# The running sum of the first expert layer goes from VectorE to GpSimd

### Which function is being tuned?

```python
logits = jnp.einsum('btd,de->bte', x, Wg) + bg
scores = jax.nn.softmax(logits, axis=-1)
topk_vals, topk_idx = jax.lax.top_k(scores, K)
w = jnp.sum(jax.nn.one_hot(topk_idx, E, dtype=x.dtype) * topk_vals[..., None], axis=-2)
out = jnp.zeros_like(x)
for e in range(E):
    h = jax.nn.gelu(jnp.einsum('btd,df->btf', x, W1[e]) + b1[e], approximate=False)
    y = jnp.einsum('btf,fd->btd', h, W2[e]) + b2[e]
    out = out + y * w[..., e, None]
```

### What does the change do?

The addition to `acc` is issued by GpSimd, two experts behind its splits; VectorE keeps the multiplication, and waits ahead of it until the sum before it has freed `tmp`.

```diff
             @block.gpsimd
...
+                def summed(e, half):
+                    n = 2 * e + half
+                    g.wait_ge(y_used, n + 1)
+                    g.wait_ge(sum_in, n + 2)
+                    g.tensor_tensor(halves(half), halves(half), wide(tmp), ALU.add).then_inc(sum_in, 1)
+
                 for e in range(EXPERTS):
...
                     split(s, e // 2 * 2 + 2, w2[s][:, :, :].rearrange("f c d -> f (c d)"), w2h[s], w2l[s])
+                    if e >= 2:
+                        for half in range(2):
+                            summed(e - 2, half)
+                for e in (EXPERTS - 2, EXPERTS - 1):
+                    for half in range(2):
+                        summed(e, half)
...
             @block.vector
...
                     v.wait_ge(y_ps, n + 1)
+                    v.wait_ge(sum_in, n + 2)
                     v.tensor_tensor(wide(tmp), wide(PS[:, 4 + 2 * (e % 2) + half, 0:HALF_TOK]),
                                     GB[e % 2][:, 8 * half:8 * half + 8, :], ALU.mult).then_inc(y_used, 1)
-                    v.wait_ge(y_used, n + 1)
-                    v.tensor_tensor(halves(half), halves(half), wide(tmp), ALU.add).then_inc(sum_in, 1)
-                    v.wait_ge(sum_in, n + 3)
```

More of the change, by code:

```diff
@@ L686, in first_experts @@
             group = lambda e, half, c: 2 * FCHUNKS * e + FCHUNKS * half + c
+            halves = lambda half: acc[:, 8 * half:8 * half + 8, 0:TOK]
+            wide = lambda a: a.rearrange("p (b q) -> p b q", q=TOK)
             @block.sync
@@ L880, in _ @@
                 v.sem_inc(g_ready, 1)
-                halves = lambda half: acc[:, 8 * half:8 * half + 8, 0:TOK]
-                wide = lambda a: a.rearrange("p (b q) -> p b q", q=TOK)
                 def low(i):
```

### What does the profiler show before the change?

The page is one execution under the profiler, slowest core; times in us unless marked ns, Lnnn a source line. Parts: engine busy times, 40 slices in busy tenths (PEclk is TensorE's granted clock), DMA queues, the critical chain, the costliest instruction groups (busy, mean ns, idle before and its releaser), DMA issues. The chain is left out here.

```text
span 535.1 us, 10311 instructions; the slowest of 8 cores (526.4 to 535.1 us)
## 1 busy us (share of the span) xinstructions
PE 471.6 (88%) x4009; PEld 404.0 (75%) x4009; DVE 369.3 (69%) x902; ACT 258.5 (48%) x489; POOL 100.1 (19%) x132
## 2 busy tenths in 40 slices
PE   4988999997899789999887986899999987899884
PEld 4786889997789267779774886789999876677884
DVE  4349699984466977863584975688887474878346
ACT  2338778883312255551254860476654241555342
POOL 3025335410002200000312203144110233000010
PEclk9999999999899879999989997999999997999998
DMA  4032379999620369994021001367000353340000
GB/s 100 14 81 80 112 215 223 250 254 249 119 55 2 114 232 207 209 163 126 0 80 36 2 1 57 74 175 226 1 1 1 88 116 76 73 104 2 2 2 6
DMA packets 59887, 52.57 MB, mean 98 GB/s; under 512 B 8996, under 2 KB 53294, under 8 KB 59838
## 3 DMA queue, kind: packets, MB, share of 16 engines
q1 hardware_dynamic: 59306, 51.64, 39.9%
q10 hardware_dynamic: 532, 0.26, 0.2%
HBM read 47.04 MB, written 0.09 MB: 88 GB/s over the span
## 5 line engine op out<-in xcount | busy, mean ns | idle before, releaser
L115 PE MATMUL PS<-all_ident 128*128 128x128 f32 x722 | 96.2, 289 | 13.6 <-PEq L245 6.4
L115 PEld LDWEIGHTS PS<-all_ident 128*128 128x128 f32 x722 | 91.1, 203 | 15.9 <-issue 15.1
L887 DVE TENSOR_TENSOR l0f_hl<-l_P,l0f_hh 128x448 fp32r<-128x448 f32 x64 | 46.4, 774 | 6.4 <-ACT l0f_hh L830 5.7
L822 ACT ACTIVATE l_P<-PS,l_P 128x448 f32<-128x448 f32 x64 | 40.3, 641 | 13.0 <-PE PS L756 13.0
L1985 ACT CAST l2att_PT<-PS 125x512 fp32r<-125x512 f32 x42 | 21.9, 594 | 29.6 <-PE PS L1917 29.6
L2796 DVE TENSOR_REDUCE l3att_parts<-PS 112x1 f32<-112x500 f32 x48 | 30.2, 671 | 6.6 <-PE PS L2562 6.1
L830 ACT CAST l0f_hh<-l_P 128x448 fp32r<-128x448 f32 x64 | 34.6, 570 | 0.0
L2025 DVE TENSOR_REDUCE l2att_neg<-PS 128x1 f32<-128x1500 f32 x14 | 24.1, 1719 | 10.1 <-PE PS L1910 10.1
L1181 ACT ACTIVATE l_P<-l_P,l1c_small 128x500 f32<-128x500 f32 x24 | 16.8, 702 | 27.5 <-DVE l1c_small L1231 27.5
L2031 DVE TENSOR_TENSOR l2att_PT<-PS,l2att_PT 125x512 fp32r<-125x512 f32 x42 | 26.3, 680 | 2.4 <-ACT l2att_PT L1985 2.4
L754 PE MATMUL PS<-l_cTs 128*128 128x448 f32 x64 | 23.7, 370 | 1.9 <-ACT l_P L822 1.7
(11 more groups left out here) (599 smaller groups left out, 1181.9 us busy)
## 6 DMA issues: line engine op xcount, KB each, us to landing
all_stock<-in_ctxT SPq DMA_DIRECT2D x12, 750.0 KB, 7.6
l0f_w<-in_L_ffn_W SPq DMA_DIRECT2D x16, 256.0 KB, 4.1
all_stock<-in_L_ffn_w SPq DMA_DIRECT2D x16, 256.0 KB
l_spare<-in_ctx SPq DMA_DIRECT2D x6, 672.0 KB
l0f_GB<-l0f_gates SPq DMA_DIRECT2D x8, 448.0 KB, 7.6
l_cT<-in_ctxT SPq DMA_DIRECT2D x4, 750.0 KB, 7.7
l_W<-in_ctx SPq DMA_DIRECT2D x4, 672.0 KB
l_QC<-in_ctxT SPq DMA_DIRECT2D x2, 750.0 KB, 9.5
```

Source lines behind the costliest of these rows:

```text
L115: pe.matmul(self.PS[:, bank, 0:128], self.ident[:, :], self.ident[:, :], start=True, stop=True)
L822: act.activation(hf[i % RING], PS[:, c, 0:HALF_TOK], ACT.Gelu, bias=b1[:, e, c:c + 1]).then_inc(h_in, 1)
L887: v.tensor_tensor(hl[:, half, c, :], hf[i % RING], hh[:, half, c, :], ALU.subtract).then_inc(hl_in, 1)
```

### How long did it take before?

| | before |
|---|---|
| device time, median of 3 runs | 536.36 us (534.77 to 539.74) |
| profiled execution: span of the slowest core | 535.1 us |
| spans of the 8 cores | 526.4 to 535.1 us |
| busy over the whole span: TensorE, VectorE, ScalarE, GpSimd | 471.6, 369.3, 258.5, 100.1 us |
| remainders `hl`, VectorE, x64 | 46.4 us busy, mean 774 ns |
| gelu, ScalarE, x64 | 40.3 us busy, mean 641 ns |
| high parts `hh`, ScalarE, x64 | 34.6 us busy, mean 570 ns |

### Did it help?

Change in run time: +1.2%.

The kernel after takes 543.26 us (median of 4 runs, 541.45 to 545.22), beside 536.9 us before (4 runs, 534.77 to 539.74): the ratio is 1.0122, 95% interval 1.0077 to 1.0168. It is slower by 6.4 us. The profiled execution of after took 545.2 us by its own time; its slowest core has a span of 543.5 us. Some executions of every kernel here show a lower granted clock on one die and take longer; times and ratios leave them out.

The account below looks back on a forecast made before the run. The prediction took TensorE to set the pace, with steady rounds unaffected. It added 0.5 us at 70 to 80 us and 0.5 us at the end: 536.4 + 1.0 = 537.4 us, range 534.8 to 540.2 with eight chances in ten.

Parts of the forecast that it names:

- TensorE sets the pace: Between about 60 and 130 us TensorE was taken to decide the time; VectorE busy for 9.86 of 10 us.
- 1.2 us of relief an expert: Sixteen additions leaving VectorE, at 0.62 us alone and 1.75 beside GpSimd's work, were to free some 1.2 us per expert.
- the second multiply 3.3 us behind the outputs: In steady state, VectorE's second-half multiply was to wait for GpSimd's W2 split (0.75 + 1.42 us) and sum (1.1 us).
- the remainders' delay of 1.0 to 1.5 us: Remainders after the second multiply come this much later; TensorE, wanting them some 7.3 us after the outputs, should not notice.
- The way to a slower kernel that the prediction named: A 1.5 us hand-over showing in each of six periods: 9 us with contention, 545 us; slower by over 1% given 0.07.
- The term of 0.5 us at 70 to 80 us: First two experts' sums run one after another, W1 of expert 3 is split behind them: 0.5 us added.
- The 0.5 us at the end: Last multiply waits for TensorE, and the last sum costs 1.1 instead of 0.62 us: another 0.5 us.

### Why was the prediction wrong?

The main cause of the measured outcome, 6.4 us, is that the second half's multiply now waits for the one product buffer `tmp` behind GpSimd's split of W2 and its sum, 4.2 us behind the outputs, while the remainders behind it are slowed by GpSimd's work, from 5.94 to 8.44 us per expert. Both stand in one loop: outputs, split and sum (4.24 us), multiply (0.54), four remainders (4.63), and TensorE's last outputs matmuls with the hand-over (1.15). It takes 10.56 us, where TensorE's own work for an expert takes 9.76, so TensorE loses 0.8 us each time it waits for the last remainder.

Most of the cost then reached the end through SyncE's queue: the load of the last gates, with the loads for later layers in order behind it, waits for a multiply that came 7.1 us later (109.3 to 116.4 us, mean of the cores), and the stage ends when the last of these is issued (134.5 to 138.2 us). With the keys of two sequences loaded ahead of the wait for the gates' buffer the kernel took 538.85 us, 4.4 us less than the changed kernel, with TensorE no faster over the stage.

Both parts of the loop were tried alone. With a second product buffer, so without the wait, and with the sums still on GpSimd, the kernel took 1.0005 times the time before, and the round, the time of one expert on VectorE, was 9.76 us again. With a wait for the split added to the kernel before, and nothing more on GpSimd, the round was 9.65 us and the ratio 1.0018 (0.9992 to 1.0044). The slow remainders can cost without the wait, though, when VectorE's own work grows past 9.76 us: with sixteen idle additions on GpSimd in the kernel before it grew to 11.69 us and the kernel took 545.31 us; with the first sum ahead of the split it was 10.29 us and the kernel took 542.27 us.

Point by point:

- The prediction said that TensorE sets the pace and VectorE is nearly full. That was right, and it was the warning: on core 1 VectorE has 9.5 us of work in a round of 9.76.
- It credited VectorE with 1.2 us of relief an expert. An expert has two additions, and by the 0.62 and 1.75 us that it quotes they are 2.37 us, so the sum was halved. But the slower remainders took 2.50 us back. The prediction saw GpSimd stretch an addition from 0.62 to 1.75 us and did not charge the same to 64 remainders, which also read two operands from SBUF. They went from 774 to 981 ns in the mean.
- It put the second multiply 3.3 us behind the outputs; it came 4.2 us behind, as the sum began 2.7 us after the start of the split and took 1.42, not 2.2 and 1.1.
- It held the remainders' delay of 1.0 to 1.5 us against some 7.3 us until TensorE wants them, and put the steady rounds at no cost. This is the step that failed. It timed the start of the remainders, at their old duration; TensorE ran out at the fourth. The four took 4.7 us where they had taken 3.6, and were done 9.4 us behind the outputs; TensorE had then been idle for 0.54 us by the trace and lost 0.8 us in the round, in three rounds of core 1.
- It left out the loads, at no cost and without a reason. The multiply frees the gates' buffer, and SyncE issues in order, so 6.9 us of lateness on core 1 passed to the loads behind it. With only the gates' load held back, and the engines as before, the kernel took 1.0045 (1.0019 to 1.0070) times as long, some 2.4 us.
- The way to a slower kernel that the prediction named, a hand-over that shows in each period because the remainders meet a longer occupied GpSimd, at 545 us, has the right mechanism on the engines; it was given a chance of 0.07 for over 1%, and the measured ratio is 1.22% up. That its time is so near is in part luck: it came from 1.5 us in each of six periods, where TensorE lost 0.8 us in three, and it had no loads in it.
- The term of 0.5 us at 70 to 80 us was about right: TensorE lost some 0.7 us more between 60 and 80 us. The 0.5 us at the end did not decide anything: the stage ends with SyncE, 7.6 us after TensorE went idle in the profile after.

What is open: in the profiled executions the next stage starts 3.7 us later in the mean, and the kernel is 6.4 us slower. Further time appears behind the stage, among it about 2 us in the attention of the third layer (111.6 to 113.6 us between two marks, mean of the cores). No run looked into that. The second buffer shortens the loop and brings the gates forward at once; no run has the loads moved ahead together with a shorter loop, so the parts of the two routes are known only from the 4.4 us above.

### What carries over to other kernels?

Before work is moved from a full engine to one beside which its instructions were seen to slow down, make two sums, with every two-operand instruction at the duration it has beside the other engine. One is the full engine's own work in a round. The other follows each loop of waits once round, from the outputs over the hand-over to the last result that the pacing engine needs for the next outputs. If either sum passes the round of the pacing engine, the relief turns into a loss. A buffer of its own for each half opened the loop here. Look also at what the moved instruction releases: a load held behind it holds every load behind that one in the queue.

### What did the runs show of the hardware?

- A remainder of 128x448 with both inputs in SBUF takes 606 ns to 1722 ns in the kernel after, according to what GpSimd does; the multiply of the same size, with one input in PSUM, takes 607 to 625 ns in all 16 cases. The Trainium skill, "SBUF — State Buffer", section "Who interferes with whom", says that a VectorE instruction with two SBUF inputs contends with a GpSimd instruction that reads SBUF, and that one with at most one SBUF input, outside the modes that take both port pairs, does not. The traces agree, by these durations.
- GpSimd pays as well: in the kernel after its sum takes 1.13 to 1.16 us alone and 1.41 to 1.55 us beside remainders, its cast of 128x512 0.61 and 1.00 us.
- The same instructions cost more or less by their placing alone: two sums and two splits an expert on GpSimd went with 8.44 us of remainders in the kernel after, 8.85 with two buffers and 9.38 with the first sum ahead of the split.
- Issues on SyncE can take long: the last gates took 0.33 us, while the keys of one sequence, two issues, held SyncE for 5.6 us before and 6.2 after, with the DMA engines at a share of 1.0 and more. The next stage started 0.5 us after the last of them in both kernels.
